# Both first layers of the edge network on quarters of the array, in one block behind the transposes

## The diff under test

- **Layout.** `z_ps` is used by halves of its two banks. The first layer writes columns 0 to 255 of both banks, the second layer columns 256 to 511. In the first layer the bank is the step `n` of the pair and the half of the partitions is the part `r`; in the second it is the other way round. `h1` and `h2` change their shapes to match.
- **Matmuls.** `z1` is four matmuls of 64 rows, 64 columns of weights and 256 columns of data, one on each quarter of the array (`tile_position` (0 or 64, 0 or 64)). `z2` is four of the same kind. Before, `z1` was two matmuls over the full array with 256 columns, one in each step, and `z2` was one over the full array with 512.
- **Place.** `z2` of pair `k + 1` and `z1` of pair `k + 2` both stand in the even step, behind the transposes. The odd step has neither, and neither stands before `dst_part` any more.
- **ScalarE.** Both silus (`second`, then `first`) are in the even step behind the copy of the values, and both wait for the end of `z1`, which comes behind `z2` on TensorE.
- **Waits.** `radial(k)` waits for `s_h1` at `k + 2`, which implies that `h2` is there and that `z_ps` has been read. VectorE's scaling waits for the rows of its pair itself.

The diff:

```diff
--- before.py
+++ after.py
@@ -881,8 +881,8 @@
             idx = tb("idx", [P, 2, 2 * G], i32)
             gath = tb("gath", [P, U, SUB, C])
             hotT = tb("hotT", [P, 4, TE], f32r)
-            h1 = tb("h1", [P, 2, 2, P])
-            h2 = tb("h2", [P, 2 * CE])
+            h1 = tb("h1", [P, 2, CE])
+            h2 = tb("h2", [P, 2, 2, P])
             apart = tb("apart", [P, 4, CE])
             row_below = tb("row_below", [P, 1])
             spare = tb("spare", [P, 1])
@@ -1118,6 +1118,7 @@
                 def scale_rad(g, j):
                     t = G * g + j
                     k = t // 2
+                    dve.wait_ge(s_rows[k % 2], 80 * (k // 2) + 80)
                     dve.wait_ge(s_rad, k + 1)
                     dve.scalar_tensor_tensor(rads[:, j % 4:j % 4 + 2].rearrange("p n (i e) -> p (n i) e", i=2),
                                              rad_ps[:, :, :].rearrange("p n (i e) -> p (n i) e", i=2), b3[:, :],
@@ -1206,12 +1207,15 @@
             def _(act):
                 def first(k):
                     act.wait_ge(s_z1, k + 1)
-                    act.activation(h1[:, :, :, :].rearrange("p i r e -> p r i e"), z_ps[:, 0, :].rearrange("p (r i e) -> p r i e", r=2, i=2),
-                                   ACT.Silu, bias=b1[:, :]).then_inc(s_h1, 1)
+                    act.activation(h1[:, :, :], z_ps[:, :, 0:CE], ACT.Silu, bias=b1[:, :]).then_inc(s_h1, 1)
 
                 def second(k):
-                    act.wait_ge(s_z2, k + 1)
-                    act.activation(h2[:, :], z_ps[:, 1, :], ACT.Silu, bias=b2[:, :]).then_inc(s_h2, 1)
+                    if k + 1 < NPAIR:
+                        act.wait_ge(s_z1, k + 2)
+                    else:
+                        act.wait_ge(s_z2, k + 1)
+                    act.activation(h2[:, :, :, :].rearrange("p i r e -> p r i e"), z_ps[:, :, CE:2 * CE].rearrange("p r (i e) -> p r i e", i=2),
+                                   ACT.Silu, bias=b2[:, :]).then_inc(s_h2, 1)
 
                 def measure(g, j):
                     k = (G * g + j) // 2
@@ -1231,8 +1235,11 @@
                     t = G * g + j
                     if there(t - 1):
                         copy_values(*later(g, j, -1))
+                    if j % 2 == 0 and there(t + 2):
+                        second(t // 2 + 1)
+                        if there(t + 4):
+                            first(t // 2 + 2)
                     if j % 2 and there(t + 1):
-                        second((t + 1) // 2)
                         prepare_hotT(*later(g, j, 1))
                     if group(g - 1) and j == 12:
                         n = g - 1
@@ -1241,8 +1248,6 @@
                     if there(t):
                         act.wait_ge(s_a, t + 1)
                         act.activation(sil[:, j % 8], a_ps[:, :], ACT.Silu, bias=ba[:, :]).then_inc(s_sil, 1)
-                    if j % 2 and there(t + 3):
-                        first((t + 3) // 2)
                     if group(g - 1) and j == 11:
                         n = g - 1
                         act.wait_ge(s_soft, KS * n + 17)
@@ -1262,24 +1267,33 @@
 
             @block.tensor
             def _(pe):
-                def z1(k, r):
+                def z1(k):
                     u = k % (UA // 2)
-                    if r == 0:
-                        pe.wait_ge(s_attr[u], 64 * (k // (UA // 2)) + 64)
-                        need(pe, s_h1, k)
-                    product = pe.matmul(z_ps[:, 0, CE * r:CE * (r + 1)], lhsT=w1[:, r], rhs=attr[:, 2 * u:2 * u + 2].rearrange("p i e -> p (i e)"),
-                                        start=True, stop=True)
-                    if r:
-                        product.then_inc(s_z1, 1)
-
-                def z2(k):
-                    pe.matmul(z_ps[:, 1, :], lhsT=w2[:, :], rhs=h1[:, :, :, :].rearrange("p i r e -> p (i r e)"), start=True, stop=True).then_inc(s_z2, 1)
-
-                def radial(k):
-                    pe.wait_ge(s_h2, k + 1)
+                    pe.wait_ge(s_attr[u], 64 * (k // (UA // 2)) + 64)
                     for n in range(2):
                         rows = slice(FC * n, FC * (n + 1))
-                        last = pe.matmul(rad_ps[:, n, :], lhsT=w3[rows, :], rhs=h2[rows, :], start=True, stop=True, tile_position=(FC * n, 0))
+                        for r in range(2):
+                            last = pe.matmul(z_ps[FC * r:FC * (r + 1), n, 0:CE], lhsT=w1[rows, r, rows],
+                                             rhs=attr[rows, 2 * u:2 * u + 2].rearrange("p i e -> p (i e)"), start=True, stop=True,
+                                             tile_position=(FC * n, FC * r))
+                    last.then_inc(s_z1, 1)
+
+                def z2(k):
+                    for r in range(2):
+                        rows = slice(FC * r, FC * (r + 1))
+                        for n in range(2):
+                            last = pe.matmul(z_ps[FC * n:FC * (n + 1), r, CE:2 * CE], lhsT=w2[rows, rows], rhs=h1[rows, n, :], start=True, stop=True,
+                                             tile_position=(FC * r, FC * n))
+                    last.then_inc(s_z2, 1)
+
+                def radial(k):
+                    if k + 1 < NPAIR:
+                        pe.wait_ge(s_h1, k + 2)
+                    else:
+                        pe.wait_ge(s_h2, k + 1)
+                    for n in range(2):
+                        rows = slice(FC * n, FC * (n + 1))
+                        last = pe.matmul(rad_ps[:, n, :], lhsT=w3[rows, :], rhs=h2[rows].rearrange("p i r e -> p (i r e)"), start=True, stop=True, tile_position=(FC * n, 0))
                     last.then_inc(s_rad, 1)
 
                 def dst_part(g, j):
@@ -1347,9 +1361,11 @@
                             last = pe.matmul(xT_ps[:, s * P:(s + 1) * P], lhsT=gath[:, j % U, s], rhs=ident[:, :], is_transpose=True,
                                              start=False, stop=True, skip_group_check=True)
                         last.then_inc(s_xT, 1)
-                        if there(t // 2 * 2 + 4):
-                            z1(t // 2 + 2, q)
                         if q == 0:
+                            if there(t + 2):
+                                z2(t // 2 + 1)
+                            if there(t + 4):
+                                z1(t // 2 + 2)
                             pe.wait_ge(s_rads, t // 2 + 1)
                     if group(g - 1):
                         small_read(g - 1, j)
@@ -1373,15 +1389,12 @@
                         for s in range(SUB):
                             last = pe.matmul(v_ps[:, s * P:(s + 1) * P], lhsT=msgT[:, q, s * P:(s + 1) * P], rhs=wv[:, :], start=True, stop=True)
                         last.then_inc(s_v, 1)
-                        if q == 0 and there(t + 2):
-                            z2(t // 2 + 1)
                         if there(t + 1):
                             dst_part(*later(g, j, 1))
-                for r in range(2):
-                    z1(0, r)
-                z1(1, 0)
+                z1(0)
+                pe.wait_ge(s_h1, 1)
                 z2(0)
-                z1(1, 1)
+                z1(1)
                 radial(0)
                 dst_part(0, 0)
                 stream(pe, step)
```

## What the kernel has to compute

```
message = msg_src[src] + msg_dst[dst]
rad_w   = silu(silu(attr @ w1 + b1) @ w2 + b2) @ w3 + b3   # 32 -> 64 -> 64 -> 128
message = message * edge_weight * rad_w
alpha, value = message @ w_sep + b_sep                     # 128 each, 8 heads
score   = <smooth_leaky_relu(alpha), alpha_dot>            # one number per head
out[dst] += value * softmax over the edges of one dst (score)
```

## Baseline

| what | value |
|---|---|
| median of 3 runs | 5045.86 us (5043.74 to 5046.71) |
| the profiled execution | 5048.61 us, its span 5046.1 us |
| TensorE, VectorE, ScalarE, GpSimd busy | 95%, 77%, 52%, 73% |
| 270 to 4900 us: TensorE, VectorE busy | 4597.90 and 3627.30 of 4630 us |
| granted clock of TensorE in that stretch | 1.00, its upper level |
| steps, groups of 16, pairs | 832, 52, 416 |

### Its profile

One profiled execution on the slowest core, in us unless ns is written; L12 is line 12 of the kernel. 1 busy time (PEld: TensorE's weight loads), 2 busy tenths in 40 slices (PEclk: granted clock), 3 DMA queues, 4 the chain that ended last, 5 costly groups with the idle time before them and its releaser, 6 DMA issues. The chain is left out here.

```text
span 5046.1 us, 92924 instructions
## 1 busy us (share of the span) xinstructions
PE 4810.6 (95%) x28995; PEld 3437.8 (68%) x28995; DVE 3892.4 (77%) x6981; ACT 2640.2 (52%) x3992; POOL 3696.0 (73%) x3491
## 2 busy tenths in 40 slices
PE   3599999999999999999999999999999999999975
PEld 2456777777777777777777777777777777777764
DVE  6547877878777787877877787787777778777777
ACT  2455555555555555555555555555555555555521
POOL 2377777777777777777777777777777777777716
PEclk9799999999999999999999999999999999999975
DMA  6666766666666666667666676766666666666635
GB/s 188 191 200 199 211 208 208 208 208 208 201 212 210 208 205 210 205 203 214 208 208 204 208 209 202 213 207 210 206 206 209 203 213 206 209 207 206 210 79 159
DMA packets 889683, 1019.25 MB, mean 202 GB/s; under 512 B 161781, under 2 KB 778009, under 8 KB 888864
## 3 DMA queue, kind: packets, MB, share of 16 engines
q1 hardware_dynamic: 758843, 774.32, 47.5%
q0 software_dynamic: 108784, 223.44, 18.1%
q10 hardware_dynamic: 21556, 15.50, 1.2%
HBM read 863.59 MB, written 152.34 MB: 201 GB/s over the span
## 5 line engine op out<-in xcount | busy, mean ns | idle before, releaser
L1057 POOL DMA_INDIRECT gath<-msg_src,idx x3328 | 3553.2, 1068 | 1064.6 <-issue 964.9
L1243 ACT ACTIVATE sil<-a_ps,ba 128x512 f32<-128x512 f32 x832 | 572.0, 688 | 1671.0 <-PE a_ps L1366 1670.2
L1374 PEld LDWEIGHTS v_ps<-wv,msgT 128*128 128x128 f32 x6656 | 835.4, 191 | 526.3 <-issue 526.3
L1304 PEld LDWEIGHTS rad_ps<-wval,hot 128*128 128x128 f32 x6656 | 905.3, 193 | 74.0 <-DVE wval L1145 30.5
L1304 PE MATMUL rad_ps<-wval,hot 128*128 128x136 f32 x6656 | 923.0, 282 | 27.8 <-DVE wval L1145 26.5
L1176 DVE TENSOR_TENSOR msgT<-xT_ps,rads 128x512 f32<-128x512 f32 x832 | 575.2, 691 | 455.9 <-PE xT_ps L1347 410.5
L1374 PE MATMUL v_ps<-wv,msgT 128*128 128x128 f32 x6656 | 924.1, 282 | 0.0
L1366 PE MATMUL a_ps<-msgT,wa 128*128 128x512 f32 x1664 | 878.9, 610 | 9.1 <-DVE msgT L1176 9.1
L1122 DVE SCALAR_TENSOR_TENSOR rads<-rad_ps,b,rows_bc 128x1024 f32<-128x1024 f32 x416 | 534.1, 1284 | 294.8 <-PE rad_ps L1282 294.8
L1293 PE MATMUL xT_ps<-hotT,win 128*128 128x256 f32 x3328 | 731.3, 342 | 0.0
L1197 DVE SCALAR_TENSOR_TENSOR sil<-a_ps,sil 128x512 f32<-128x512 f32 x832 | 568.8, 684 | 208.0 <-ACT sil L1243 207.8
(11 more groups left out here) (235 smaller groups left out, 4059.2 us busy)
## 6 DMA issues: line engine op xcount, KB each, us to landing
rows_bc<-edge_rows SPq DMA_DIRECT2D x416, 768.0 KB
win<-msg_dst SPq DMA_DIRECT2D x1664, 128.0 KB
sums<-run SPq DMA_DIRECT2D x416, 272.0 KB
attr<-in_edge_attr_t SPq DMA_DIRECT2D x1664, 32.0 KB
gath<-msg_src,idx POOLq DMA_INDIRECT x3328
msg_dst<-dst_parts SPq DMA_DIRECT2D x98, 128.0 KB, 2.1
pen_g<-pen_rows SPq DMA_DIRECT2D x208, 32.1 KB
mask_g<-mask_rows SPq DMA_DIRECT2D x208, 32.0 KB
```

Source lines behind the costliest of these rows:

```text
L1057: pool.indirect_dma_start(gath[:, u, s], None, msg_src, bass.IndirectOffsetOnAxis(ap=idx[:, j // 8, at:at + 1], axis=0)).then_inc(s_gath[u ...
L1243: act.activation(sil[:, j % 8], a_ps[:, :], ACT.Silu, bias=ba[:, :]).then_inc(s_sil, 1)
L1304: last = pe.matmul(rad_ps[:, j % 2, AW * i:AW * (i + 1)], lhsT=hot[:, j % 4, s], rhs=wval[:, j % 4, s].rearrange("p h k -> p (h k)"), star ...
L1374: last = pe.matmul(v_ps[:, s * P:(s + 1) * P], lhsT=msgT[:, q, s * P:(s + 1) * P], rhs=wv[:, :], start=True, stop=True)
```

## A guess before measuring

TensorE, 95% busy without a hole, was taken as the bound, with VectorE's path ending together with it in the odd step. Gains of 0.92 us per group over 52 groups, 48 rounded to 45, gave 5001 us, range 4975 to 5078.

## Timing with the edit

Run time went down by 1.2%.

The changed kernel takes 4984.38 us, median of 4 runs (4981.56 to 4989.24); the kernel before on the same chip 5045.12 us. The ratio is 0.9881, 95% interval 0.9863 to 0.9898. The forecast was 5001 us in a range of 4975 to 5078. The profiled execution took 4985.44 us, its span is 4983.7.

A forecast was written before the change was run, and what follows sets the result against it.

The forecast's parts named there:

- The odd step gives 0.12, not 0.44: Odd step, transposes to radial product: removing 0.44 us of `z1` gains only 0.12, since VectorE's sums end then; 2.69 us.
- The full products give 1.21, the block takes 1.16: Even step on TensorE: full `z1` and `z2` save 1.21 us, the quarter matmuls cost 1.16; stretch 4.83 against 4.88.
- The way in: Even step, change of the array's form between the transposes and the block: 0.10 us.
- VectorE's even sums come later: Even step: VectorE's first sum starts 2.73 us behind the transposes in place of 2.38, 0.35 later.
- its gap before the odd message: VectorE's idle time of 1.25 us before the odd message, in seven of eight pairs, would be shorter by 0.35.
- Step 10 pays: In step 10's pair VectorE has no gap before the odd message, so the pair gets 0.27 us longer.
- the sign named: Sign of being right: in step 10 the message starts 0.3 us behind the transposes' end.
- The sum: Seven pairs gain 0.17 us each, one loses 0.27: 0.92 per group, 48 us over 52 groups, rounded to 45.
- the forms cost more: Rival, chance 0.20: form changes make the even step's block 1.3 to 1.45 us, so 12 to 75 us slower, 5058 to 5120.
- GpSimd keeps the time: Rival, chance 0.14: GpSimd's gathers may not follow a faster TensorE, only a few us are gained; 5035 to 5046 us.
- VectorE's wait doesn't bind: Rival, chance 0.04: the odd step gains 0.44 us and not 0.12, another 133 us; 4868 us.
- halves in turn: Rival, chance 0.07: halves of the array go one after the other, block 2.0 us, 354 us slower; 5355 us.

The follow-up runs named there:

- Experiment 1: The kernel before, with only the odd step's half of `z1` moved into the even step behind its other half, full products kept: 5168.2 us, ratio 1.0243.
- experiment 2: The kernel before with that half of `z1` moved, and VectorE taking both sums of the odd step before its first weighing: 5085.82 us, ratio 1.0080.
- experiment 5: The changed kernel, with VectorE taking both sums of the odd step before its first weighing: 5005.75 us, ratio to before 0.9920.
- experiment 4: The changed kernel with the four quarter matmuls of `z2` issued twice: 5159.78 us, 175 us more than the changed kernel.
- sums first: VectorE takes both sums of the odd step before its first weighing; here applied to the changed kernel: 5005.75 us.
- experiment 6: The changed kernel with VectorE's odd-step sums before its first weighing, and only one gather per step, its rows used four times: 4895.71 us.
- experiment 7: The changed kernel with only one gather per step, its rows used four times: 4979.49 us, ratio to before 0.9870.
- experiment 10: The changed kernel with the block and both silus moved to the odd step, and only one gather per step, its rows used four times: 4861.09 us.

## Afterwards

### Why the prediction was right, point by point

- **The odd step gives 0.12, not 0.44: shown.** 2.81 went to 2.67 (forecast 2.69). Experiment 1 repeats it (2.68) without any other change, and experiment 2 shows by VectorE's order alone what the wait is for. One detail was wrong: without VectorE's wait TensorE needs 1.06 from alpha to the radial product (experiments 2 and 5), not 1.01, so less was hidden behind VectorE than the 0.3 that I named: 2.67 less 2.44 is 0.23, and the wait in the list grew by 0.18 each, not by 0.3.
- **The full products give 1.21, the block takes 1.16: nearly.** The even stretch went from 4.88 to 4.81 (forecast 4.83). By its parts the block took 1.11 (2517.46 + 0.44 to 2519.01), and the sums behind it 1.03 in place of 0.92, together 1.22, 0.06 over my 1.16. In return the values before `dst_part` take 0.81 in place of the 0.89 that I took from the place before `z2`. Two errors of opposite sign cancel, so that 4.81 came so near to 4.83 is in part luck. The way in was 0.09 (0.53 less 0.44, forecast 0.10), a layer 0.42 to 0.44 (experiment 4).
- **VectorE's even sums come later: shown.** 2.78 against a forecast of 2.73. But its gap before the odd message was to be shorter by 0.35, and it is shorter by 0.75 on average (137.3 in place of 410.5 us, 366 times). The step missing in the reasoning is alpha: its product starts 2.58 behind the even transposes in place of 1.80, and its silu comes later with it. VectorE's alpha, which stands before the odd message, waits for that silu 265 times (263 before), in some five of eight pairs. It cost nothing here, since 0.20 us and more are left in seven of eight pairs.
- **Step 10 pays: shown.** 0.32 longer, forecast 0.27. Its message starts 0.56 behind the end of the transposes, where the sign named was 0.3.
- **The sum: too small by a fifth.** In the middle of the stage a group of 16 steps takes 87.38 us (the transposes of step 10 at 2473.43 and 2560.81), before 88.50 (2508.54 and 2597.04): 1.12 less. Six pairs gain 0.19 to 0.20, that of step 12 0.25, that of step 10 loses 0.31 to 0.32. Forecast was 0.92, with 0.17 in each of the seven. The pairs with scores gain as much as the others; for them I had taken 3 us off, in the wrong direction. From the first transposes at 255.3 to the last at 4773.1 the edge stage is 4517.8 us, before 4579.3: 61.5 less, where I had 45. Of these 16 us the rounding is 3 and the 0.20 per group some 10. The rest comes from the ends of the stage: the first two groups, in which TensorE has no sums yet, gained 4 us each, the third and the last nothing. That is the size of the 17 us by which 5001 was too high.
- **Rival "the forms cost more": out.** The two layers follow each other without a drain, 0.48 and 0.54. Counted with the late sums behind it, the block is 1.22, under the 1.27 from which nothing would be gained.
- **Rival "GpSimd keeps the time": not here, and one step further on.** The gathers of the changed kernel, from the page and with first and last start:

```profile
L1057 POOL DMA_INDIRECT gath<-msg_src,idx x3328 | 3515.3, 1056 | 1045.9 <-issue 875.0
```

```profile
L1057 POOL DMA_INDIRECT gath<-msg_src,idx x3328: 938/944/1904, 234.6 to 4765.5; - x196
```

  They fill the whole time: 3515.3 of gathers and the 1016.7 of gaps of 0.31 are 4532 us, and so long is it from the first to the last. 64 gathers of 1.056 with 0.306 before each are 87.2 us, and a group takes 87.4. With sums first a gather is 1.060 on average, so 87.4 us again, while TensorE alone would need 85.5 (the middle of the stage in experiment 6). The lead shows the same: gathers started less transposes done, at 1000, 1500, 2000, 2500, 3000 and 4000 us, is 12 to 14 in the kernel before, 5 to 8 in the changed one, and 2 to 7 with sums first. The changed kernel had next to no reserve left and lost nothing (experiment 7); a kernel with 0.2 us less per pair loses more than it gains.
- **Rivals "VectorE's wait doesn't bind" and "halves in turn": out,** by experiments 1 and 4. What the prediction weighed against the block, that two quarters of the same rows would take turns, doesn't hold for this 64 x 64 grid: 0.44 per layer, not 0.85.

How long a gather takes depends on what VectorE does when it starts. In the changed kernel a gather takes 0.94 to 0.96 us where it starts within the message, alpha or the scaling, which have an input in PSUM. Where it starts within the table of ones, whose two inputs lie in SBUF, it takes 1.41 on average, and within the softmax's scans up to 1.90. So 64 gathers that met none of these would take 64 x 1.25 = 80 us, an estimate, and how many meet them depends on how the two lists stand to each other. Why that comes to 87.4 us in two of these kernels and to 86.5 with the block in the odd step is not settled. Leaving gathers out takes their transfers away as well, so it doesn't part GpSimd's own time from that of the transfers.

### What to carry to other kernels

Ask of work that is taken off a full engine which wait ends at the next semaphore: here 0.44 us in the odd step were worth 0.13, because VectorE arrived at the same time. The same work is worth more where the other engine has slack, so put what must stay (the block) where the wait is: in the odd step it was worth another 38 us, and 118 with the gathers out of the way (4979.5 less 4861.1). And look for the next engine's reserve in its own row of the waits. A run that takes its work away says whether the engine holds this kernel back, not how much is left: it gave 1 and 5 us for two kernels, and the next step lost 110. What tells it is that in the changed kernel hardly a gap before a gather is longer than the 0.3 that stands before each. To know what the next step is worth, take the work away in that step's kernel, as experiments 6 and 10 do.

### What the runs showed that I had not expected

- A layer of four 64 x 64 quarters of 256 columns costs 0.42 us, as much as one full product of the same columns (0.44). What comes on top for one block of two layers is 1.22 - 0.85 = 0.37: 0.09 on the way in, 0.05 in the first layer (0.48), 0.11 in the second (0.54), and 0.11 in the eight matmuls behind (1.03 for 0.92).
- A better order on VectorE made the kernel 21 us slower, for the most part through GpSimd, which neither VectorE nor TensorE waits for in the kernel that it was tried on.
